# Group sums with image-wise stationaries, and a coefficient chain moved from VectorE to GpSimd, in the last stage of a four-layer convolution kernel

## What was changed

The two products over the whole chunk go. In their place the per-image values are multiplied into the 0/1 matrix: `gap_sel` (GpSimd) and `hot_sel` (VectorE) hold, for each of the 16 images, a stationary of 32 columns, 1024 columns in all. `pe_weighted_sum` multiplies each image's 49 columns of the chunk with that image's stationary: 32 matmuls of 49 columns in place of 8 of 196, twice for a chunk. The variance and coefficient chain moves from VectorE to GpSimd (`g_var`, `g_coef_rows`). The lists of steps of VectorE, TensorE, ScalarE and GpSimd are reordered, and many steps have another age. The rest of the kernel is the same.

```diff
+        def v_hot_sel(v, it):
             wait(v, "qv", it + 1)
             wait(v, "sim_mm", it - 1)
-            done(v.tensor_tensor(by_image(prod[it % 2][:, :, :]), by_image(z2[it % Z2S][:, :, :]),
-                                 over_positions(qv[:, :, :]), ALU.mult), "prod")
+            done(v.tensor_tensor(hot_sel[it % 2][:, :, :, :], over_images(sel[:, :, :]), over_groups(qv[:, :, :]), ALU.mult), "hot_sel")
...
+        def pe_weighted_sum(pe, bank, weights, src):
+            for j in range(NQ):
+                for t in range(KT):
+                    for q in range(4):
+                        b = NQ * q + j
+                        mm = pe.matmul(bank[G * q:G * q + G, S * j:S * j + S], weights[:, t, b, :], src[:, t, S * b:S * b + S],
+                                       start=(t == 0), stop=(t == KT - 1))
+            return mm
...
-            done(pe_group_sum(pe, p_sum[:, 0:QC], gapped), "gap_mm")
+            done(pe_weighted_sum(pe, p_sum, gap_sel, z2[it % Z2S]), "gap_mm")
...
-            done(pe_group_sum(pe, p_stat[:, 0:QC], prod[it % 2]), "sim_mm")
+            done(pe_weighted_sum(pe, p_stat, hot_sel[it % 2], z2[it % Z2S]), "sim_mm")
...
-            done(g.tensor_tensor(by_image(gapped[:, :, :]), by_image(z2[it % Z2S][:, :, :]),
-                                 over_positions(W["gate_gap"][:, it, :, :]), ALU.mult), "gapped")
+            done(g.tensor_tensor(gap_sel[:, :, :, :], over_images(sel[:, :, :]), over_groups(W["gate_gap"][:, it, :, :]), ALU.mult), "gap_sel")
...
+        def g_var(g, it):
+            n = GS * S
+            wait(g, "moment", it + 1)
+            wait(g, "coef_mm", it)
+            g_then(g, it, g.tensor_scalar(minus_mean[:, :], moment[:, 0, :], -0.5 / n, None, ALU.mult), "var_raw", 0, 4)
+            g_then(g, it, g.tensor_tensor(mean2[:, :], minus_mean[:, :], minus_mean[:, :], ALU.mult), "var_raw", 1, 4)
+            g_then(g, it, g.tensor_scalar(power[:, :], moment[:, 1, :], 0.25 / n, None, ALU.mult), "var_raw", 2, 4)
+            g_then(g, it, g.tensor_tensor(var[:, :], power[:, :], mean2[:, :], ALU.subtract), "var_raw", 3, 4)
+            done(g.tensor_scalar(var[:, :], var[:, :], 0.0, 1e-5, ALU.max, ALU.add), "var_ok")
...
+        def g_coef_rows(g, it):
+            wait(g, "rstd_ok", it + 1)
+            g_then(g, it, g.tensor_tensor(rstd_of[:, :, :], by_quarter(rstd[:, :]), quarter[:, :, :], ALU.mult), "std", 0, 3)
+            done(g.tensor_tensor(coef_rows[:, 0, :, :], by_quarter(minus_mean[:, :]), rstd_of[:, :, :], ALU.mult), "coef_rows")
+            g_then(g, it, g.tensor_tensor(std[:, :], var[:, :], rstd[:, :], ALU.mult), "std", 1, 3)
+            g_then(g, it, g.tensor_scalar(std[:, :], std[:, :], 1.0, None, ALU.add), "std", 2, 3)
+            done(g.tensor_tensor(coef_rows[:, 1, :, :], by_quarter(std[:, :]), quarter[:, :, :], ALU.mult), "coef_rows")
```

More of the change, by code:

```diff
@@ L967, in gate_and_attention_phase @@
         x4 = [sb("x4_0", [128, KT, COLS]), sb("x4_1", [128, KT, COLS])]
-        prod = [sb("prod0", [128, KT, COLS]), sb("prod1", [128, KT, COLS])]
+        hot_sel = [sb("hot_sel0", [128, KT, NB, G]), sb("hot_sel1", [128, KT, NB, G])]
         pick = sb("pick", [128, KT, COLS])
-        gapped = sb("gapped", [128, KT, COLS])
+        gap_sel = sb("gap_sel", [128, KT, NB, G])
         sq = sb("sq3", [128, KT, COLS])
@@ L975, in gate_and_attention_phase @@
         moment = sb("moment", [128, 2, NQ])
-        mean = sb("mean3", [128, NQ])
+        minus_mean = sb("minus_mean", [128, NQ])
+        power = sb("power", [128, NQ])
         mean2 = sb("mean2", [128, NQ])
@@ L1046, in gate_and_attention_phase @@
         names = """consts params logged std_mm met_sp
-            sq_ok s_mm s_ev gapped gap_mm gap_ev found last hot placed apart gauss dsum
-            hot_mm picked qv prod sim_mm sim sim_centred sim_squared ssq sstd sinv context
+            sq_ok s_mm s_ev gap_sel gap_mm gap_ev found last hot placed apart gauss dsum
+            hot_mm picked qv hot_sel sim_mm sim sim_centred sim_squared ssq sstd sinv context
             tanh gate_ok gate2 weighed moment var_raw var_ok rstd_ok gate_r std coef_rows coef_mm coef
@@ L1072, in over_positions, with over_images, over_groups @@
             return ap.unsqueeze(3).to_broadcast([128, KT, NB, S])
+        def over_images(ap):
+            return ap.unsqueeze(2).to_broadcast([128, KT, NB, G])
+        def over_groups(ap):
+            return ap.unsqueeze(3).to_broadcast([128, KT, NB, G])
         def g_image(ap):
@@ L1141, in v_qv @@
             done(v.tensor_reduce(qv[:, :, :], by_image(pick[:, :, :]), AX.X, ALU.add), "qv")
-        def v_prod(v, it):
+        def v_hot_sel(v, it):
             wait(v, "qv", it + 1)
             wait(v, "sim_mm", it - 1)
-            done(v.tensor_tensor(by_image(prod[it % 2][:, :, :]), by_image(z2[it % Z2S][:, :, :]),
-                                 over_positions(qv[:, :, :]), ALU.mult), "prod")
+            done(v.tensor_tensor(hot_sel[it % 2][:, :, :, :], over_images(sel[:, :, :]), over_groups(qv[:, :, :]), ALU.mult), "hot_sel")
         def v_dsum(v, it):
@@ L1194, in v_moment @@
                                  weighed[:, :, :].rearrange("g k (b s) -> g (k b) s", b=NQ), AX.X, ALU.add), "moment")
[L1196 to L1205, removed]
         def v_gate_r(v, it):
@@ L1212, in v_gate_r @@
                                         ALU.mult, ALU.mult), "gate_r")
[L1214 to L1228, removed]
         def v_coef(v, it):
@@ L1283, in run @@
                     step(v, at[age], *more)
+            run(v_dsum, 3)
+            run(v_hot, 2)
+            run(v_share, 5)
+            run(v_coef, 4)
+            run(v_zg, 4, 0)
+            run(v_sim, 3)
+            run(v_dist, 2)
+            run(v_ssq, 3)
+            run(v_zg, 4, 1)
             run(v_x4, 5, 0)
-            run(v_dist, 2)
             run(v_context, 3)
             run(v_x4, 5, 1)
+            run(v_gate, 3)
+            run(v_picked, 2, 0)
+            run(v_g, 4)
+            run(v_moment, 3)
             run(v_find, 1)
[L1290 to L1296, removed]
+            run(v_picked, 2, 1)
             run(v_max, 4)
-            run(v_coef_rows, 3)
+            run(v_qv, 2)
             run(v_gate_r, 3)
[L1300 to L1308, removed]
+            run(v_hot_sel, 2)
         def pe_group_sum(pe, bank, src):
@@ L1334, in pe_gap @@
         def pe_gap(pe, it):
-            wait(pe, "gapped", it + 1)
+            wait(pe, "gap_sel", it + 1)
             wait(pe, "s_ev", it + 1)
-            done(pe_group_sum(pe, p_sum[:, 0:QC], gapped), "gap_mm")
+            done(pe_weighted_sum(pe, p_sum, gap_sel, z2[it % Z2S]), "gap_mm")
         def pe_sim(pe, it):
-            wait(pe, "prod", it + 1)
+            wait(pe, "hot_sel", it + 1)
             wait(pe, "coef", 2 * it - 1)
-            done(pe_group_sum(pe, p_stat[:, 0:QC], prod[it % 2]), "sim_mm")
+            done(pe_weighted_sum(pe, p_stat, hot_sel[it % 2], z2[it % Z2S]), "sim_mm")
         def pe_hot(pe, it, t):
@@ L1426, in run @@
                     step(pe, at[age], *more)
[L1428 to L1434, removed]
             run(pe_gate, 4, 1)
-            run(pe_turn, 5)
             run(pe_out, 5, 0)
@@ L1442, in pe_round @@
             run(pe_hh, 4, 0)
+            run(pe_hot, 2, 1)
             run(pe_scores, 4)
-            run(pe_hot, 2, 1)
+            run(pe_hh, 4, 1)
+            run(pe_hh, 4, 2)
+            run(pe_hh, 4, 3)
+            run(pe_coef, 3)
+            run(pe_gate, 3, 0)
+            run(pe_gap, 1)
+            run(pe_sim, 2)
+            run(pe_turn, 4)
         def a_sums(a, it):
@@ L1528, in run @@
                     step(a, at[age], *more)
+            run(a_f, 5, 0)
+            run(a_sums, 2)
+            run(a_f, 5, 1)
             run(a_rest, 5, 0)
+            run(a_hh, 5, 0)
+            run(a_square, 1)
             run(a_rest, 5, 1)
-            run(a_hh, 5, 0)
+            run(a_hh, 5, 1)
             run(a_exp, 5, 0)
+            run(a_gauss, 3)
             run(a_exp, 5, 1)
-            run(a_hh, 5, 1)
             run(a_hh, 5, 2)
-            run(a_rest, 5, 2)
-            run(a_square, 1)
             run(a_hh, 5, 3)
@@ L1541, in a_round, with g_gap_sel @@
             run(a_sim_square, 3)
+            run(a_gap, 2)
+            run(a_rest, 5, 2)
             run(a_rest, 5, 3)
-            run(a_gap, 2)
-            run(a_sums, 1)
             run(a_tanh, 3)
-            run(a_gauss, 2)
-            run(a_f, 4, 0)
             run(a_gate2, 3)
-            run(a_f, 4, 1)
-        def g_gapped(g, it):
-            z2_there(g, it)
+        def g_gap_sel(g, it):
             wait(g, "gap_mm", it)
-            done(g.tensor_tensor(by_image(gapped[:, :, :]), by_image(z2[it % Z2S][:, :, :]),
-                                 over_positions(W["gate_gap"][:, it, :, :]), ALU.mult), "gapped")
```

(25 more changed lines are left out.)

## The program it belongs to

```python
x = x + L0(_gn(x))      # 1x1 convolution with gathered rows
x = x + L1(_gn(x))      # linear attention with a 5x5 depthwise part
x = x + L2(_gn(x))      # a gate from group similarities
x = x + L3(_gn(x))      # 49 x 49 attention in every image

def _L2_conv_ref(x, weight, bias, one, zero, theta, scale):   # g = 32 groups of 8 channels
    v = x.reshape(bg, cg, hw)
    s = v.sum(axis=1)
    idx = jnp.argmax(s, axis=1)
    q_val = jnp.take_along_axis(v, idx[:, None, None], axis=2)[..., 0]
    sim_max = jnp.einsum('nc,ncs->ns', q_val, v)
    gap = v.mean(axis=2)
    sim_gap = jnp.einsum('nc,ncs->ns', gap, v)
    ...
    sim = sim_max * D * zero + sim_gap * one
    ctx = (sim - sim.mean(axis=2)) / std * weight + bias
    return x * jax.nn.sigmoid(ctx)          # one gate for the 8 channels of a group

def _L3_conv_ref(x, Wq, Wk, Wv, gamma):
    f, g, hh = Wq @ xf, Wk @ xf, Wv @ xf
    beta = jax.nn.softmax(f^T g, axis=1)
    return gamma[0] * (hh @ beta) + xf
```

## Baseline

| what | value |
|---|---|
| time, median of 3 runs | 1951.59 us (1949.77 to 1953.18) |
| the profiled execution's own time | 1959.19 us |
| span of that execution | 1957.4 us |
| TensorE busy in the span | 1714.9 us (88%) |
| VectorE busy | 1275.5 us (65%) |
| ScalarE busy | 975.2 us (50%) |
| GpSimd busy | 308.9 us (16%) |

### One profiled run, no edit

One profiled execution on the slowest core, in us unless ns is written; L12 is line 12 of the kernel. 1 busy time (PEld: TensorE's weight loads), 2 busy tenths in 40 slices (PEclk: granted clock), 3 DMA queues, 4 the chain that ended last, 5 costly groups with the idle time before them and its releaser, 6 DMA issues. The chain is left out here.

```text
span 1957.4 us, 43415 instructions
## 1 busy us (share of the span) xinstructions
PE 1714.9 (88%) x16396; PEld 1143.8 (58%) x16396; DVE 1275.5 (65%) x2887; ACT 975.2 (50%) x2581; POOL 308.9 (16%) x269
## 2 busy tenths in 40 slices
PE   1699999999999999999877888998998459999998
PEld 1355555555655555556655666666666236667666
DVE  4577777777556555644234344777777669999995
ACT  0254544454545444545333444545445127777776
POOL 1000000001111111100211211000000025555553
PEclk9899999999999999999888999999999659999999
DMA  3112222226557576647989888546543131211201
GB/s 107 42 67 83 83 83 83 83 83 182 176 184 208 165 219 195 198 143 184 256 213 263 239 251 258 158 118 165 135 122 110 52 123 45 89 67 67 80 39 50
DMA packets 208812, 267.53 MB, mean 137 GB/s; under 512 B 110872, under 2 KB 162208, under 8 KB 208608
## 3 DMA queue, kind: packets, MB, share of 16 engines
q1 hardware_dynamic: 198208, 225.95, 39.9%
q10 hardware_dynamic: 10240, 38.54, 6.2%
q0 software_dynamic: 160, 0.26, 0.0%
HBM read 149.11 MB, written 115.61 MB: 135 GB/s over the span
## 5 line engine op out<-in xcount | busy, mean ns | idle before, releaser
L500 DVE TENSOR_TENSOR vk<-p_vk,mask_vo 128x512 f32<-128x512 f32 x256 | 176.4, 689 | 459.7 <-PE p_vk L393 459.6
L835 POOL COPY q<-qd 98x768 f32<-98x768 f32 x128 | 110.1, 897 | 1060.8 <-DMA qd<-qkv_scratch 821.9
L427 PE MATMUL p_dw<-tw,q 98*64 98x98 f32 x3072 | 192.9, 261 | 73.3 <-ACT agg_out L695 40.9
L668 ACT ACTIVATE half_b<-p_qkv 98x384 f32<-98x384 f32 x256 | 134.0, 523 | 242.2 <-PE p_qkv L352 231.5
L695 ACT ACTIVATE agg_out<-p_dw 128x294 f32<-128x294 f32 x256 | 106.4, 416 | 240.7 <-PE p_dw L427 216.4
L427 PEld LDWEIGHTS p_dw<-tw,q 98*64 98x64 f32 x3072 | 143.7, 139 | 136.5 <-issue 54.4
L453 PE MATMUL p_g<-o,w_proj 128*128 128x392 f32 x512 | 203.9, 523 | 3.4 <-DVE var L556 2.9
L352 PE MATMUL p_qkv<-w_qkv,half_a 128*98 128x384 f32 x512 | 194.6, 504 | 6.7 <-DVE half_a L572 6.7
L352 PE MATMUL p_qkv<-w_qkv,z_odd 128*98 128x384 f32 x512 | 191.0, 496 | 1.8 <-DVE z_odd L572 1.8
L405 PE MATMUL p_out<-vk,qr 128*49 128x136 f32 x2048 | 169.7, 286 | 8.5 <-DVE oN L515 5.8
L712 ACT ACTIVATE o<-p_turn 128x196 f32<-128x196 f32 x256 | 85.2, 333 | 166.5 <-PE p_turn L414 165.2
(11 more groups left out here) (212 smaller groups left out, 3166.8 us busy)
## 6 DMA issues: line engine op xcount, KB each, us to landing
qkv_scratch<-half_b SPq DMA_DIRECT2D x32, 1176.0 KB
qd<-qkv_scratch SPq DMA_DIRECT2D x64, 588.0 KB
agg_scratch<-agg_out ACTq DMA_DIRECT2D x128, 294.0 KB, 5.6
tw<-in_w_toep SPq DMA_DIRECT2D x256, 110.2 KB
half_a<-agg_scratch SPq DMA_DIRECT2D x48, 392.0 KB, 6.5
half_b<-agg_scratch SPq DMA_DIRECT2D x48, 392.0 KB, 6.7
half_a<-in_x SPq DMA_DIRECT2D x16, 784.0 KB, 4.6
x_scratch<-xb SPq DMA_DIRECT2D x16, 784.0 KB, 4.2
```

The costliest lines, as they stand in the source:

```text
L427: mm = pe.matmul(p_dw[NP * cp:NP * cp + NP, PR * s:PR * s + PR], q2[:, U % Q2, DB_CH * cp + 3 * (f % DB_FILLS) + s, :, :].rearrange("r w q ...
L500: v.tensor_tensor(dst[:, :, 0:128].rearrange("p k (c n) -> p k c n", c=HC), src[:, :, 0:2 * D].unsqueeze(2).to_broadcast([128, 4, HC, 2 * D]),
L668: a.activation(raw[:, e, g % 4, :, r], p_qkv[r][0:PR, 0:QKV], ACT.Copy).then_inc(raw_ev, 1)
L835: g.tensor_copy(q2[:, U % Q2, DB_CH * cp:DB_CH * cp + DB_CH, :, :].rearrange("r n w q -> r w n q"), qd[:, :, at:at + DB_CH, :]).then_inc(q ...
```

## Timing with the edit

The edit hardly moved the run time (-0.44%).

| | kernel before | kernel after |
|---|---|---|
| time, median of 8 runs each, side by side | 1957.49 us | 1946.59 us |
| ratio | 1 | 0.9956 (95% interval 0.9939 to 0.9973) |
| span of the profiled execution | 1957.4 us | 1943.9 us |

The account below looks back on a forecast made before the run. TensorE was to become the bound: 20.7 us of work after gaining 1.5 us, plus half a microsecond of waits, gives 21.2 us a round, 0.5 us less, times 16 is 8 us. Forecast 1943 us, between 1925 and 1964.

Parts of the forecast that it names:

- VectorE sets the round before the change: Last stage, old kernel: VectorE's instructions run back to back and set the round of 21.74 us.
- VectorE loses 2.3 us: VectorE, per round: loses a 1.78 us product and 1.7 us of chain, gains a product of about 1.17 us.
- TensorE gains 1.5 us and becomes the bound: TensorE, per round: 64 short passes replace 16 long ones, twice; about 1.5 us more, to 20.7 us, the new bound.
- Half a microsecond of TensorE waits, and so 21.2 us: TensorE, per round: half a microsecond of waits left on top of 20.7 us makes a round of 21.2 us.
- Half a microsecond, times 16, is 8 us: Last stage: each round 0.5 us shorter, times 16, saves 8 us.
- Filling and draining change by less than 5 us: Start and end of the last stage: filling and draining should change by less than 5 us.
- The rival of 1966 us: Old 2 us of TensorE waits survive the new order: round 22.7 us, time 1966 us; chance of slower 0.26.

## Afterwards

### Why the prediction was right in its time and wrong in its terms

**The main cause.** The kernel became 0.44% faster (ratio 0.9956) because the rounds of the last stage became shorter, by 8.8 us from the first to the last `wqk` matmul. A steady round, from one start of the matmuls through `wqk` to the next, fell from 21.74 to 21.24 us. The image-wise stationaries are what pays: put into the old order by themselves they gave a ratio of 0.9975, while the new order with the chain on GpSimd but the old products gave 1.0035, slower than before. With both together the round is a loop of VectorE's own back-to-back instructions and ScalarE's exponentials: 16.04 us from VectorE's reciprocal to its next maximum, and 5.21 us from there over the eight exponentials back to the reciprocal. With ScalarE's 0.9 us for the Gaussian moved out from between the exponentials, and nothing else changed, VectorE's wait for the last exponential went, the round fell to 20.84 us and the ratio to 0.9918.

**VectorE sets the round before the change.** Borne out in part. It was busy 20.78 us of 21.74. The stationaries alone, in the old order, took 1.05 us from its busy time, but only 0.26 us from the round, and it then waited 0.65 and 0.31 us at two places: another limit was close behind it.

**VectorE loses 2.3 us.** The instructions did: the product fell by 0.57 us (1.78 to 1.22) and 1.34 us of chain instructions went, with their gaps about 2.2 us. The step that failed is the addition of 196 columns beside GpSimd, which "may change either way" and got no price. In the steady rounds it grew from 1.52 to 2.19 us and the addition for `base`, which the prediction did not name, from 0.19 to 1.50 us, while the centring of the similarity, which had run beside GpSimd's work before, fell from 1.15 to 0.36 us. Net 1.2 us came back as stalls, and 0.4 us as the wait for the last exponential: 2.2 - 1.2 - 0.4 is 0.6 us, near the measured 0.5. That the addition stalled behind GpSimd was shown by cutting GpSimd's product for `gap_sel` to one image: the addition took 0.36 us, while `base`, beside another GpSimd product that was left whole, stayed at 1.50 us. For `base` and the centring it is read from the timeline. This is the sum of VectorE's row and not what a stall costs the round: with the 1.8 us of the largest one gone the round only fell to 21.07 us, where a second limit stands.

The VectorE instructions that stalled read both operands from SBUF, while the products with one operand in PSUM kept their 0.96 us beside GpSimd's work. The Trainium skill says this in "SBUF — State Buffer", section "Who interferes with whom": a VectorE instruction with two SBUF inputs contends with a GpSimd instruction that reads SBUF, for ports that are locked exclusively, and issue order decides who blocks. The traces agree on who contends: 0.36 us against 2.19 us, by whether the whole of `gap_sel` is in the way. On the order they show that the first to start does not always go first. The addition began at 1773.35 us, while GpSimd's product for `rest` still ran; GpSimd's `gap_sel` began 0.08 us later, and the addition ended only after it. A moved addition of 0.36 us that began 1.41 us ahead of `gap_sel` took 3.52 us, behind GpSimd's products for `rest` and `gap_sel`.

**TensorE gains 1.5 us and becomes the bound.** Wrong in size and in consequence. The price of 22 to 27 ns for a short pass was taken from passes of 66 columns in the layer before. Here 64 passes of 49 columns cost 0.96 us busy, 15 ns each, against 0.91 us for the 16 long ones of 196, which move the same 3136 columns: 0.1 us a round for both sums, not 1.5. And TensorE did not become the bound, although its matmuls fill 98% of the round: with 0.85 us of the matmuls through `wv` left out the round stayed at 21.24 us, at full clock. The Trainium skill's "Perfetto Trace Analysis", section "Identifying the Most-Contended Engine", warns that matmul busy share is not a good measure of headroom and names the busy share of weight loads instead; this trace agrees, since weight loads are busy 15.84 us of the round, 75%.

**Half a microsecond of TensorE waits, and so 21.2 us.** The right number by luck. TensorE's term was 1.4 us too large, and VectorE's row lacked 1.6 us of stalls and waits; by the prediction's terms that row would have been about 19.4 us, and it is the one that came out at 21.24. Nor did TensorE's waits shrink to half a microsecond: by the prediction's own estimate of 19.2 us of work, with 0.1 us more, about 1.9 us of them are left.

**Half a microsecond, times 16, is 8 us.** Near the total of 8.6 us, but not by 16 equal rounds. Steady rounds end near 1880 us and not at 1900: the first 12 gave 5.5 us, and the last three, which were 17.8 to 20.3 us long before, gave another 3.4 us.

**Filling and draining change by less than 5 us.** Borne out: 2.5 us less to fill, 3.5 us more to drain.

**The rival of 1966 us,** TensorE's old waits surviving beside 1.5 us of new work, did not come, because the new work did not; by the estimate above most of the waits did survive.

What stays open is what holds the old order with stationaries at 21.48 us. The second limit after the change is known only by its time, 21.07 us with the stall taken away; that it runs over GpSimd's product for `sc` and TensorE is read from the waits, not shown by a run.

### What to carry to other kernels

Before work is moved to GpSimd or reordered beside it, list which VectorE instructions with both operands in SBUF will run beside GpSimd's, and price each with the length of the GpSimd instruction. Here a saving of 2.2 us in VectorE's row shrank by 1.2 us that way, and one addition moved to a worse place took 3.2 us longer in each round. Then ask what the row is worth to the round: taking away the largest stall gave 0.17 us.

An engine that is 98% busy is not thereby the limit: follow the waits once around the round, add up the loop, and test it by taking a piece out of it without moving the others; here 0.9 us of ScalarE work moved elsewhere gave almost as much again as the whole change. Price many short matmuls from the same form in the same stage where it can be had, and otherwise give a range down to the time of as many columns in long passes. Multiply the gain of a round by the rounds that are steady, and price the first and last ones by themselves.

### What the runs showed of the hardware

64 matmul passes of 49 columns against 32-column stationaries, spread over four column groups, ran in 0.72 us from the start of one sum to the start of the next (1770.46 to 1771.18 us), 11 ns each, weight loads included. The 16 passes of 196 columns through `sel` took 0.69 us by the same measure (1777.74 to 1778.43 us). I had expected twice that of the short ones.

Less TensorE work can make the kernel slower. With half of the product through `wv` gone TensorE stood about 2 us in each round waiting for ScalarE to read its result out of PSUM, the granted clock of the rounds was 0.92 and 0.85, and they took 21.43 and 23.02 us in place of 21.24 us. The time, 1965.47 us in one run, was longer than any of the eight of the kernel after (1943.63 to 1951.94 us). These shares are means of two levels: within such a round the clock was 1.00 (2.4 GHz) or 0.50 (1.2 GHz), and in the shorter of the two it was 0.50 from 1689.3 to 1692.7 us, after a wait of 2.1 us that had ended at 1686.9 us.

Where the moved addition held TensorE up for 2.9 us the same was seen: one round took 23.73 us at a clock of 1.00 and the one before it 28.82 us at 0.81.

```profile
1723.98:1752.80 28.82, 25.63 (x293) 19.94 (x291) 21.78 (x37) 15.84 (x49) 11.17 (x18) 0.81 0.14 48
1752.80:1776.53 23.73, 20.54 (x293) 15.80 (x291) 21.60 (x37) 15.79 (x49) 11.14 (x18) 1.00 0.18 60
```

In the slower one the clock was 0.50 from 1742 to 1751 us, right after the wait, and two sums that take 0.87 and 0.85 us at full clock took 1.53 and 0.97 us. In the faster one TensorE stood idle as long, and the clock stayed at 1.00, so the wait alone does not decide.
